# Cross-attention and two feed-forward layers on eight cores: folded weights with x, four wide dummies, denominators ahead of value products, leaf parts on GpSimd

## The chip, the cores and the metric

The kernel runs on one Trainium2 chip, the same program on each of its 8 cores; core b takes batch element b, and the cores exchange nothing. The metric is the device time in microseconds of the slowest core. The compute engines of a core are TensorE (PE, with its weight loads PEld), VectorE (DVE), ScalarE (ACT) and GpSimd (POOL); SyncE (SP) issues most DMAs. Each engine works off its own instructions in the order in which they are written; between engines there are semaphores only.

## What is computed

Per batch element: a stream x of 128 tokens by 128 features, and a context of 120 tokens. Four residual steps follow each other, each on the normalised stream `ln(x)`:

```python
x = x + xattn0(ctx, ctx, ln(x))    # 16 heads of width 8, softmax over 120 context tokens, then Wo, bo
x = x + moe(ln(x))                 # 2 shared and 16 routed experts, the 4 largest router weights count, gelu
x = x + xattn1(ln(x), ctx, mask)   # one head of width 128, masked softmax, biases on q, k, v, out
x = x + fff(ln(x))                 # three hard tree networks (q, k, v): 4 node decisions pick one of 16 leaves,
                                   # leaf MLP of width 64 with biases b1, b2; then softmax(q k') v over the tokens
```

In the tree networks the bias `b2` of the chosen leaf is added; the kernel multiplies a one-hot of the leaf with a table of `b2`.

## The kernel before

All work of a core is one pass over 128 tokens; there is no loop over tiles. The order is written out by hand, one block per engine, and every hand-over is a named semaphore. Products are 128 by 128 in float32, so one instruction of the program shows as two in the trace; dummies in float16 (`warm`, L558) show as one. PSUM has eight banks, named anew in each stage.

**Head.** `px` (x transposed), `x_sb`, `heads` (the small query and key weights) and `pk` (the context transposed) are loaded. TensorE runs six dummies of 512 columns, then folds the query and key weight into one block-diagonal matrix (L610; VectorE masks it into `bd`, L402), centres x (L615) and forms the queries (L619). VectorE spreads the context into four head groups (`ctxpad`, L398), takes the row statistics (L404 to L408), GpSimd the power −1/2 (L257), and TensorE spreads that over the columns (L563).

**First attention.** `scores()` (L568) and `scoresT()` (L575) build the scores in both orientations; VectorE takes the row maxima (`negmax`, L414), `less_max(j)` (L582) subtracts those of head group j in PSUM, ScalarE takes the exponential (`probT`, L316). `denominators(j)` and `values(j)` (both L590) sum the four groups into two banks; their reciprocal (`rden`, L422) and the product `onT` (L425) follow the last of them. The output product (L665, L666) adds `onT` times the folded output weight `cvoc` to the bank that already holds the centred x (L659 to L661).

**Mixture of experts.** `x1cT` is the centred stream, L673 the router, L684 the up products (the pair numbered RAW works on the stream that is not yet normalised), L394 the normalised stream, L447 the gate, L348 gelu, L460 the gated hidden parts, L712 the down products, L473 the new stream `x2`. Between these stand products that prepare the second attention from the context (L647, L649, L669, L670, L674, L675, L703), with copies on ScalarE.

**Second attention.** L725 are the scores, L731 and L735 the same transposed less the row maximum `s1max`, L363 the exponential, L738 to L740 denominator and mix.

**Tree networks.** L751 the nodes, L746 the leaf up products, L768 the counts that give the one-hot `taken`, L774 the down products. Ahead of these the table of `b2` is split into three bfloat16 parts (`lpart`, `lres`), so that a bfloat16 product with the one-hot loses nothing: two steps on VectorE ahead of x2 (L466, L468), one on ScalarE (L356), one on VectorE (L489). The rest (L800 to L808, L551) is the last attention.

Of the kernel before, what the change touches and what calls it, by code (L numbers as in the profile page):

```python
# [16 lines left out]
ALU = mybir.AluOpType  # L17
# [5 lines left out]
DM = D + 1  # L23
# [22 lines left out]
X_T, X_BO, X_END = 0, 128, 129  # L46
# [8 lines left out]
P_K, P_B, P_C, P_V, P_M = 0, 120, 240, 248, 376  # L55
# [3 lines left out]
def build(nc: bass.Bass, x, headw, packx, packk, packb, packc, half, mask, maskT, up0, down0, w1, w2, leafb, out):  # L59
    stack = ExitStack()  # L60
    with stack:
# [3 lines left out]
        def sem(name):  # L65
# [5 lines left out]
        x_sb, heads = sb("x_sb", [T, D]), sb("heads", [HD, D + HD])  # L71
# [33 lines left out]
        ltanh, lless, linv = sb("ltanh", [T, EXPERTS]), sb("lless", [T, EXPERTS]), sb("linv", [T, EXPERTS])  # L105
        lsum, lrec = sb("lsum", [T, 1]), sb("lrec", [T, 1])
# [20 lines left out]
        lres, ldown = sb("lres", [128, NETS, D]), lpart[PARTS - 1]  # L127
        right, taken = sb("right", [NETS * NODES, T], F16), sb("taken", [128, NETS, T], BF16)
# [10 lines left out]
        s_x, s_wh, s_px, s_pk, s_half, s_pb, s_pc, s_mask = (  # L139
            sem(n + "_loaded") for n in ("x", "head_weights", "packx", "packk", "half", "packb", "packc", "mask"))  # L140
# [3 lines left out]
        s_const, s_cm0, s_cen, s_bm0, s_bm, s_id0, s_id, s_mi0, s_zero, s_tiny = (  # L144
            sem("minushalf_ready"), sem("centring_filled"), sem("centring"), sem("blocks_filled"), sem("blocks"), sem("identity_filled"), sem("identity"),
            sem("minus_identity_filled"), sem("zero_ready"), sem("tiny_ready"))
        s_vp, s_op, s_pad = sem("value_pad"), sem("one_pad"), sem("context_pad")
        s_fold, s_bd, s_xc0p, s_xc0, s_xqp, s_xq, s_rb0, s_xqn = (
            sem("folded"), sem("folded_blocks"), sem("x0_centredT_psum"), sem("x0_centredT"), sem("queries_psum"), sem("queries"),
# [18 lines left out]

        s_cp, s_cpr, s_mk, s_vomp, s_vom = (
# [25 lines left out]
        WARM0, WARM1 = bank[3], bank[1]  # L195
# [14 lines left out]
        def _(sp):  # L210
            sp.dma_start(heads[:, :], headw).then_inc(s_wh, 16)
            sp.dma_start(pk[:, :], packk).then_inc(s_pk, 16)
            sp.wait_ge(s_px, 16)
            sp.dma_start(pb[:, :], packb).then_inc(s_pb, 16)
            sp.dma_start(pc[:, :], packc).then_inc(s_pc, 16)
            sp.dma_start(down0_sb[:, :, :], down0).then_inc(s_down0, 16)
            sp.dma_start(mask_sb[:, :], mask.broadcast_to([128, S2])).then_inc(s_mask, 16)
            sp.dma_start(maskT_sb[:, :], maskT).then_inc(s_maskT, 16)
            sp.dma_start(up0_sb[:, :], up0).then_inc(s_up0, 16)
            sp.dma_start(leafb_sb[:, :, :], leafb).then_inc(s_leafb, 16)  # L220
# [8 lines left out]
        def _(pool):  # L229
# [10 lines left out]
            pool.memset(blocks[:, :, :], 1.0).then_inc(s_bm0, 1)  # L240
# [13 lines left out]
            pool.memset(minushalf[:, :], -0.5).then_inc(s_const, 1)  # L254
            pool.wait_ge(s_const, 1)
# [4 lines left out]
            pool.memset(vpad[:, :], 0.0).then_inc(s_vp, 1)  # L260
            pool.memset(onepad[:, :], 0.0).then_inc(s_op, 1)

            def slots(pad):

                return bass.AP(pad, 0, [list(pad[:, :].ap[0]), [136, GROUPS], [32, PER], [1, HD]])

            pool.wait_ge(s_op, 1)
            pool.memset(slots(onepad), 1.0).then_inc(s_op, 1)
            pool.wait_ge(s_pb, 16)
            pool.wait_ge(s_vp, 1)  # L270
# [33 lines left out]
        def _(act):  # L304
# [596 lines left out]
```

## Time and profile before

| what | value |
|---|---|
| median of 3 runs | 50.21 us (49.98 to 50.41) |
| the profiled execution | 50.58 us |
| span of its slowest core (core 4) | 48.6 us |
| spans of all cores | 44.6 to 48.6 us |
| TensorE matmul busy on core 4 | 42.5 us, 87% of the span |
| weight loads, VectorE, ScalarE, GpSimd | 32.4, 23.4, 18.9, 14.4 us |

The busy time of TensorE counts dummies too, and ends of matmuls are modelled, so that 87% is not work that has to be done. The kernel is as fast as the slowest of eight cores that do the same work, so core 4 is the one to read, and a core with a short span shows what the same instructions can take. Line numbers such as L568 are lines of the kernel before.

### The profile page before, as it was taken

How to read it: one execution, taken by the hardware profiler on the slowest of the kernel's cores; microseconds unless marked ns; L12 is line 12 of the kernel's file. 1: busy time of each engine (PE TensorE's matmuls, PEld its weight loads, DVE VectorE, ACT ScalarE, POOL GpSimd, SP SyncE). 2: the span in 40 equal slices, each digit the busy share in tenths (PEclk: the TensorE clock that was granted, in tenths of full speed). 3: DMA queues.
4: the chain of work that ended last, by engine and by line, in shares of the span. 5: the costliest groups of instructions: out<-in, count | busy, mean ns of one | idle time of the engine just before them, and what ended most of it. 6: DMA issues, size and time to landing. Idle time of an engine off the chain costs nothing.

```text
span 48.6 us, 984 instructions; the slowest of 8 cores (44.6 to 48.6 us)
## 1 busy us (share of the span) xinstructions
PE 42.5 (87%) x362; PEld 32.4 (67%) x362; DVE 23.4 (48%) x67; ACT 18.9 (39%) x56; POOL 14.4 (30%) x40
## 2 busy tenths in 40 slices
PE   1999899999899999697999989999999999996300
PEld 1318666688667748686996434688899999993100
DVE  0001902395020282268998655554989695821200
ACT  0640250004469911346999423000080999025000
POOL 3870089800000000659000190034009099100000
PEclk9999999999999999999999999999999999999999
DMA  0447997399999989870000000000000000000010
GB/s 0 71 61 179 250 251 218 81 342 290 328 354 303 354 307 395 293 283 40 10 13 0 0 0 7 0 0 0 0 7 0 0 0 0 0 0 0 13 52 2
DMA packets 2028, 5.47 MB, mean 113 GB/s; under 512 B 607, under 2 KB 1383, under 8 KB 1767
## 3 DMA queue, kind: packets, MB, share of 16 engines
q1 hardware_dynamic: 1735, 5.28, 35.9%
q10 hardware_dynamic: 288, 0.13, 1.0%
q8 instruction: 3, 0.05, 0.4%
q14 instruction: 2, 0.02, 0.1%
HBM read 5.34 MB, written 0.07 MB: 111 GB/s over the span
## 4 chain that ended last, share of the span: by engine, by line
PE 80%; DVE 5%; ACT 4%; issue 3%; POOL 1%; DVEq 0%
PE bank L746 12%; PE bank L774 11%; PE bank L558 11%; PE bank L590 5%; PE bank L684 5%; PE bank L568 4%; PE bank L712 4%; PE bank L575 4%; PE bank L582 3%; PE bank L563 2%; PE bank L619 2%; PE bank L610 1%; PE bank L647 1%; ACT probT L316 1%; POOL rstd L233 1%
## 5 line engine op out<-in xcount | busy, mean ns | idle before, releaser
L558 PE MATMUL bank<-zero 128*128 128x128 f16 (+1 forms) x40 | 9.4, 350 | 1.0 <-DVE zero L396 1.0
L233 POOL TENSOR_TENSOR rstd<-ve,minushalf 128x1 f32<-128x1 f32 x3 | 1.7, 571 | 18.0 <-ACT square L328 10.1
L558 PEld LDWEIGHTS bank<-zero 128*128 128x128 f16 x40 | 4.1, 121 | 2.8 <-issue 1.5
L301 POOL TENSOR_TENSOR hid<-biased,taken 128x512 f32<-128x512 f32 x3 | 3.9, 1299 | 4.3 <-ACT biased L373 4.3
L373 ACT ACTIVATE biased<-bank,pc 128x128 f32<-128x128 f32 x8 | 2.3, 367 | 6.2 <-PE bank L746 6.2
L316 ACT ACTIVATE probT<-bank 120x512 f32<-120x512 f32 x4 | 2.3, 597 | 5.4 <-PE bank L582 5.4
L746 PE MATMUL bank<-x3nT,w_sb 128*128 128x128 f32 x32 | 4.2, 280 | 0.0
L746 PEld LDWEIGHTS bank<-x3nT,w_sb 128*128 128x128 f32 x32 | 3.8, 192 | 0.1
L774 PE MATMUL bank<-hid,w_sb 128*128 128x128 f32 x32 | 3.8, 277 | 0.0
L774 PEld LDWEIGHTS bank<-hid,w_sb 128*128 128x128 f32 x32 | 3.7, 192 | 0.0
L414 DVE TENSOR_REDUCE negmax<-bank 128x4 bf16<-128x480 f32 x4 | 2.4, 650 | 1.5 <-PE bank L568 1.5
L575 PEld LDWEIGHTS bank<-xqn,ctxpad 32*120 32x120 f32 x32 | 2.0, 319 | 0.9 <-issue 0.5
L398 DVE TENSOR_TENSOR ctxpad<-pk 128x480 f32<-128x480 f32 x1 | 0.7, 659 | 3.7 <-DMA pk<-in_packk 3.7
L373 ACT ACTIVATE biased<-scaled,pc 128x128 f32<-128x128 f32 x8 | 2.4, 405 | 0.0
L774 PE MATMUL bank<-w_sb,hid 128*128 128x128 f32 x16 | 2.3, 276 | 0.0
L684 PE MATMUL bank<-x1nT,up_sb 128*128 128x128 f32 x14 | 2.0, 282 | 0.3 <-DVE x1nT L394 0.3
L533 DVE SCALAR_TENSOR_TENSOR hid<-biased,taken 128x512 f32<-128x512 f32 x2 | 2.2, 1092 | 0.1
L746 PE MATMUL bank<-x3cT,w_sb 128*128 128x128 f32 x16 | 2.2, 281 | 0.0
L746 PEld LDWEIGHTS bank<-x3cT,w_sb 128*128 128x128 f32 x16 | 2.0, 195 | 0.2 <-issue 0.2
L684 PEld LDWEIGHTS bank<-x1nT,up_sb 128*128 128x128 f32 x14 | 1.7, 191 | 0.5 <-DVE x1nT L394 0.5
L774 PEld LDWEIGHTS bank<-w_sb,hid 128*128 128x128 f32 x16 | 2.0, 191 | 0.0
L568 PE MATMUL bank<-ctxpad,xq 32*128 32x480 f32 x8 | 2.0, 1083 | 0.0
(206 smaller groups left out, 86.0 us busy)
## 6 DMA issues: line engine op xcount, KB each, us to landing
w_sb<-in_w SPq DMA_DIRECT2D x2, 1536.0 KB, 14.5
down_sb<-in_down SPq DMA_DIRECT2D x1, 576.0 KB, 6.7
up_sb<-in_up SPq DMA_DIRECT2D x1, 576.0 KB, 8.0
pc<-in_packc SPq DMA_DIRECT2D x1, 301.5 KB, 4.3
pb<-in_packb SPq DMA_DIRECT2D x1, 193.0 KB, 3.7
leafb_sb<-in_leafb SPq DMA_DIRECT2D x1, 192.0 KB, 7.9
half_sb<-in_half SPq DMA_DIRECT2D x1, 96.0 KB, 8.8
px<-in_packx ACTq DMA_DIRECT2D x1, 64.5 KB, 1.8
```

The costliest lines, as they stand in the source:

```text
L301: pool.tensor_tensor(hid[:, 4 * g:4 * g + 4, :], biased[:, 4 * g:4 * g + 4, :], taken_of(g), ALU.mult).then_inc(s_hp, 1)
L316: act.activation(probT[:, j, :], SCT[j][0:S2, :], ACT.Exp, scale=SCALE).then_inc(s_p, 1)
L373: last = act.activation(biased[:, k, :], src, ACT.Relu, bias=pc[:, C_B1 + k:C_B1 + k + 1])
L414: dve.tensor_reduce(negmax[:, j, :], SC[j][:, 0:PER * S2].rearrange("t (p k) -> t p k", k=S2), AX.X, ALU.max, negate=True).then_inc(s_nm, 1)
L533: dve.scalar_tensor_tensor(hid[:, 4 * g:4 * g + 4, :], biased[:, 4 * g:4 * g + 4, :], 0.0, taken_of(g), ALU.max, ALU.mult).then_inc(s_hv, 1)
L558: pe.matmul(where[:, 0:cols], zero[:, :].broadcast_to([128, 128]), zero[:, :].broadcast_to([128, cols]), start=True, stop=True, skip_group ...
L568: pe.matmul(SC[j][:, 0:PER * S2], xq[32 * j:32 * j + 32, :], ctxpad[32 * j:32 * j + 32, :, :].rearrange("d p k -> d (p k)"), start=True, s ...
L575: pe.matmul(SCT[j][0:S2, p * T:(p + 1) * T], ctxpad[32 * j:32 * j + 32, p, :], xqn[32 * j:32 * j + 32, :], start=(p == 0), stop=False, til ...
L590: last = pe.matmul(dst[32 * p:32 * p + 32, 0:T], pad[:, at:at + 32], probT[:, j, p * T:(p + 1) * T], start=(j == 0), stop=(j == GROUPS - 1 ...
L684: last = pe.matmul(UP[i][:, (c - c0) * T:(c - c0 + 1) * T], up0_sb[:, c * 128:(c + 1) * 128], src[:, :], start=True, stop=True)
L746: last = pe.matmul(fup(g)[:, i * T:(i + 1) * T], w1_sb[:, c * 128:(c + 1) * 128], src[:, :], start=True, stop=True)
L774: return pe.matmul(FACC[net][:, 0:128], *((w, act) if net < 2 else (act, w)), start=start, stop=stop)
```

## The change

The query and key weights come as columns of `px` instead of a load of their own, and the fold becomes a product over 128 rows (the mask `blocks` holds 1/16). Four wide dummies stand ahead of it instead of six. Constant fills move from GpSimd to the start of VectorE. `x_sb` is issued by SyncE behind `pk`, and the later loads wait for `pk` as well as `px`; the leaf table is loaded ahead of the expert weights. `ctxpad` is built behind the statistics of x.

All value products stand behind the last denominators; the products of x go ahead of them; the context products go behind the output product, and the last of them into the second attention. The leaf parts are split by six GpSimd instructions. The router's weights go through `chosen` and `linv - 0.5` (a constant factor that the division by their sum removes), and their sum is taken later. Many dummies go.

```diff
@@ SyncE
-            sp.dma_start(heads[:, :], headw).then_inc(s_wh, 16)
             sp.dma_start(pk[:, :], packk).then_inc(s_pk, 16)
+            sp.dma_start(x_sb[:, :], x).then_inc(s_x, 16)
             sp.wait_ge(s_px, 16)
+            sp.wait_ge(s_pk, 16)
             sp.dma_start(pb[:, :], packb).then_inc(s_pb, 16)
             sp.dma_start(pc[:, :], packc).then_inc(s_pc, 16)
+            sp.dma_start(leafb_sb[:, :, :], leafb).then_inc(s_leafb, 16)
+            sp.dma_start(up0_sb[:, :], up0).then_inc(s_up0, 16)
             sp.dma_start(down0_sb[:, :, :], down0).then_inc(s_down0, 16)
...
@@ GpSimd
+            pool.wait_ge(s_leafb, 16)
+            pool.tensor_copy(lpart[0][:, :, :], leafb_sb[:, :, :]).then_inc(s_leaf, 1)
+            pool.wait_ge(s_leaf, 1)
+            pool.tensor_scalar(lres0[:, :, :], lpart[0][:, :, :], pb[:, B_P0:B_P0 + 1], None, ALU.mult).then_inc(s_leaf, 1)
...
             pool.wait_ge(s_mask, 16)
             pool.tensor_scalar(mscale[:, :], mask_sb[:, :], SCALE, None, ALU.mult).then_inc(s_mk, 1)
             pool.tensor_scalar(mneg[:, :], mask_sb[:, :], -NEG, NEG, ALU.mult, ALU.add).then_inc(s_mk, 1)
+            rstd_of(1)
+            pool.wait_ge(s_linv, 1)
+            pool.tensor_scalar(lexp[:, :], linv[:, :], -0.5, None, ALU.add).then_inc(s_lexp, 1)
@@ ScalarE, behind the last gelu
-            act.wait_ge(s_leaf, 2)
-            act.activation(lpart[1][:, :, :], lres[:, :, :], ACT.Copy).then_inc(s_leaf, 1)
+            act.wait_ge(s_mT, 2)
+            act.wait_ge(s_cp, 6)
+            act.activation(ccol[:, :], CTXP[0:S2, P_C:P_C + 1], ACT.Identity, scale=mscaleT[:, :], bias=mnegT[:, :]
+                           ).then_inc(s_ccol, 1)
+            act.activation(voT[:, :], CTXP[:, P_V:P_V + S2], ACT.Identity, bias=pc[:, C_BO:C_BO + 1]).then_inc(s_cpr, 1)
             act.wait_ge(s_xcTp, 1)
             act.activation(x2T[:, :], XT2[:, 0:T], ACT.Copy).then_inc(s_xcT, 1)
@@ VectorE
-            dve.wait_ge(s_pk, 16)
-            dve.tensor_tensor(ctxpad[:, :, :], ...
+            dve.memset(onepad[:, :], 0.0).then_inc(s_zeros, 1)
+            dve.memset(vpad[:, :], 0.0).then_inc(s_zeros, 1)
+            dve.memset(minusid[:, :], 0.0).then_inc(s_zeros, 1)
...
+            dve.wait_ge(s_px, 16)
+            dve.tensor_copy(wqrow[:, :, :], px[:, None, X_WQ:X_WQ + HD].broadcast_to([128, HEADS, HD])).then_inc(s_wq, 1)
...
@@ TensorE, head
-            warm(6)
-            pe.wait_ge(s_wh, 16)
-            pe.matmul(FOLD[:, 0:D], heads[:, 0:D], heads[:, None, D:D + HD].broadcast_to([HD, HEADS, HD]), start=True, stop=True
+            warm(4)
+            pe.wait_ge(s_wq, 1)
+            pe.matmul(FOLD[:, 0:D], wqrow[:, :, :].rearrange("p h e -> p (h e)"),
...
```

**TensorE up to the output product.** The rows below are TensorE's instructions in order of the program, first those before, from the last context product to the output product. `onepad` marks denominators, `vpad` value products, `zero` dummies, `cen` the centring matrix.

```order
L649 MATMUL bank7<-cen,pc 128x128
L590 MATMUL bank4<-probT,onepad 32x128 x4
L652 MATMUL bank6<-cen,cvoT 128x129
L590 MATMUL bank5<-probT,vpad 32x128 x4
L590 MATMUL bank4<-probT,onepad 32x128 x4
L590 MATMUL bank5<-probT,vpad 32x128 x4
L558 MATMUL bank3<-zero 128x512 x2
L659 MATMUL bank0<-epsrow 128x1
L660 MATMUL bank0<-cen,xb 128x129
L661 MATMUL bank1<-xb,cen 128x128
L558 MATMUL bank3<-zero 128x128 x4
L665 MATMUL bank0<-cvoc,onT 128x129
```

And with the change, from the third `less_max` on:

```order
L590 MATMUL bank2<-diag,negmax 120x128 x4
L649 MATMUL bank6<-pb 128x128
L590 MATMUL bank3<-diag,negmax 120x128 x4
L598 MATMUL bank4<-probT,onepad 32x128 x8
L654 MATMUL bank6<-cen,cvoT 128x129
L655 MATMUL bank1<-xb,cen 128x128
L598 MATMUL bank4<-probT,onepad 32x128 x4
L598 MATMUL bank5<-probT,vpad 32x128 x16
L662 MATMUL bank6<-cen,pc 128x128
L566 MATMUL bank3<-zero 128x128
L665 MATMUL bank0<-cvoc,onT 128x129
L666 MATMUL bank1<-onT,cvoc 128x128
```

The three context products and the wide dummies are gone from here; the products of x (two of them earlier than these rows, one behind `cvoT`) stand ahead of the last denominators, and the sixteen value products stand together behind them.

**TensorE around x2.** Before, from the down products of the experts to the denominator of the second attention:

```order
L712 MATMUL bank1<-down0_sb,gated 128x128 x8
L558 MATMUL bank7<-zero 128x512 x2
L721 MATMUL bank0<-ident,x2 128x128
L558 MATMUL bank7<-zero 128x512 x2
L725 MATMUL bank2<-aKm,x2T 128x120
L726 MATMUL bank1<-x2T,cen 128x128
L563 MATMUL bank3<-ident,rstd 128x128
L558 MATMUL bank7<-zero 128x512
L731 MATMUL bank4<-x2nT,aKm 120x128
L558 MATMUL bank7<-zero 128x512
L735 MATMUL bank4<-minusid,s1max 120x128
L558 MATMUL bank7<-zero 128x512 x2
```

With the change:

```order
L708 MATMUL bank1<-down0_sb,gated 128x128 x8
L714 MATMUL bank7<-pc,kT1 120x1
L715 MATMUL bank7<-vT1,pc 128x120
L718 MATMUL bank0<-ident,x2 128x128
L566 MATMUL bank6<-zero 128x512
L722 MATMUL bank2<-aKm,x2T 128x120
L723 MATMUL bank1<-x2T,cen 128x128
L571 MATMUL bank3<-ident,rstd 128x128
L728 MATMUL bank7<-cen,voT 120x129
L730 MATMUL bank4<-x2nT,aKm 120x128
L733 MATMUL bank4<-minusid,s1max 120x128
L566 MATMUL bank6<-zero 128x512
```

Two context products (`kT1`, `vT1`) stand ahead of the transposition of x2 and one (`voT`) ahead of the transposed scores; of the eight wide dummies in the rows before (x2 counts two) two are left.

**GpSimd between the value pad and the mask products.** Before:

```order
L271 COPY vpad<-pb 120x4x4x8
L273 MEMSET minusid 128x128
L275 AFFINE_SELECT minusid<-minusid 128x128
L277 MEMSET ones 128x128
L278 MEMSET vom 120x1
L233 TENSOR_TENSOR rstd<-ve,minushalf 128x1
L282 TENSOR_SCALAR mscale<-mask_sb 128x120
L283 TENSOR_SCALAR mneg<-mask_sb 128x120
L286 TENSOR_TENSOR aKm<-aK,mscale 128x120
```

With the change:

```order
L272 COPY vpad<-pb 120x4x4x8
L275 AFFINE_SELECT minusid<-minusid 128x128
L279 CAST lpart0<-leafb_sb 128x384
L281 TENSOR_SCALAR lres0<-lpart0,pb 128x384
L283 TENSOR_TENSOR lres<-lres0,leafb_sb 128x384
L285 CAST lpart1<-lres 128x384
L287 TENSOR_SCALAR lres0<-lpart1,pb 128x384
L289 TENSOR_TENSOR lpart2<-lres0,lres 128x384
L291 TENSOR_SCALAR mscale<-mask_sb 128x120
L292 TENSOR_SCALAR mneg<-mask_sb 128x120
L237 TENSOR_TENSOR rstd<-ve,minushalf 128x1
L295 TENSOR_SCALAR lexp<-linv 128x16
```

The power of the second normalisation (`rstd<-ve`) stood behind constant fills, and now stands behind the six leaf instructions, which wait for the leaf table, and behind the two mask products, which wait for the mask.

## Rows read from the trace of the kernel before

**Rows 1.** The view of the cores: span and mean granted clock.

```profile
core 0: 44.9 us, clock 1.000
...
core 4: 48.6 us, clock 1.000
```

**Rows 2.** Timeline, core 4, head: start, us, engine, line, tiles, [wait before].

```profile
1.20 0.46 ACTq L306 DMA_DIRECT2D x_sb<-in_x  x1
...
3.01 0.43 SPq L215 DMA_DIRECT2D pc<-in_packc  x1
...
4.64 0.66 DVE L398 TENSOR_TENSOR ctxpad<-pk 128x480 f32<-128x480 f32 x1 [3.71 <-DMA pk<-in_packk]
...
5.34 0.43 SPq L220 DMA_DIRECT2D leafb_sb<-in_leafb  x1
...
5.42 0.28 DVE L404 BATCH_NORM_STATS2 stats<-x_sb 128x6 f32<-128x128 f32 x1
...
7.28 1.98 PE L568 MATMUL bank<-ctxpad,xq 32*128 32x480 f32 x8
...
9.04 1.93 PE L575 MATMUL bank<-xqn,ctxpad 32*120 32x128 f32 x32
...
10.90 0.68 PE L582 MATMUL bank<-diag,negmax 128*120 128x128 bf16 x4
```

**Rows 3.** The same view of core 0: the two score products.

```profile
6.39 1.09 PE L568 MATMUL bank<-ctxpad,xq 32*128 32x480 f32 x8
...
7.30 1.05 PE L575 MATMUL bank<-xqn,ctxpad 32*120 32x128 f32 x32
```

**Rows 4.** DMA issues of core 4: line, KB, us to landing.

```profile
pc<-in_packc SPq DMA_DIRECT2D x1, 301.5 KB, 4.3
leafb_sb<-in_leafb SPq DMA_DIRECT2D x1, 192.0 KB, 7.9
...
x_sb<-in_x ACTq DMA_DIRECT2D x1, 64.0 KB, 3.6
```

**Rows 5.** Chain that ended last, core 4, in order of time: start, us, what.

```profile
12.36 0.65 PE bank L590 x16
...
14.83 0.64 PE bank L647 x4
...
16.47 0.79 PE bank L590 x24
17.27 0.54 PE bank L558 x2
```

**Rows 6.** Timeline of core 4 around the output product L665.

```profile
17.11 0.96 DVE L422 RECIPROCAL rden<-bank 128x128 f32<-128x128 f32 x1 [0.31 <-PE bank L590]
...
18.18 0.29 DVE L425 TENSOR_TENSOR onT<-bank,rden 128x128 f32<-128x128 f32 x1
...
18.82 0.44 PE L665 MATMUL bank<-cvoc,onT 128*128 128x129 f32 x2
```

**Rows 7.** Timeline of core 4 from there to the second stream x2 (L473).

```profile
19.75 0.57 POOL L233 TENSOR_TENSOR rstd<-ve,minushalf 128x1 f32<-128x1 f32 x1 [10.11 <-ACT square L328]
...
21.92 0.29 DVE L394 TENSOR_TENSOR x1nT<-x1cT,bank 128x128 f32<-128x128 f32 x1 [0.34 <-PE bank L563]
...
25.79 0.62 DVE L468 SCALAR_TENSOR_TENSOR lres<-lpart,pb,leafb_sb 128x384 f32<-128x384 bf16 x1
...
26.56 0.35 DVE L473 SCALAR_TENSOR_TENSOR x<-bank,lrec,x1s 128x128 f32<-128x128 f32 x1 [0.15 <-PE bank L712]
```

**Rows 8.** Timeline of core 4 in the second attention.

```profile
28.98 0.27 DVE L487 TENSOR_REDUCE s1max<-s 128x1 bf16<-128x120 f32 x1
...
29.66 0.22 PE L735 MATMUL bank<-minusid,s1max 128*120 128x128 bf16 x1
```

**Rows 9.** Core 6, stretch: us; busy PE, PEld, DVE, ACT, POOL; clock.

```profile
4.00:8.00 4.00, 2.49 (x20) 1.75 (x23) 1.68 (x6) 0.96 (x3) 1.51 (x3) 0.91 0.95 220
```

**Rows 10.** The view of tile hid: ns min/median/max on GpSimd.

```profile
L301 POOL TENSOR_TENSOR hid<-biased,taken x3: 1157/1164/1577, 36.4 to 40.0; 128x512 f32<-128x512 f32 x3
```

More of the change, by code:

```diff
@@ L54, with build @@
 C_END = C_B1 + NETS * CH
-P_K, P_B, P_C, P_V, P_M = 0, 120, 240, 248, 376
+P_C, P_V, P_M = 0, 128, 256
 H_END = NETS * 128
-def build(nc: bass.Bass, x, headw, packx, packk, packb, packc, half, mask, maskT, up0, down0, w1, w2, leafb, out):
+def build(nc: bass.Bass, x, packx, packk, packb, packc, half, mask, maskT, up0, down0, w1, w2, leafb, out):
     stack = ExitStack()
@@ L105, in build @@
         ltanh, lless, linv = sb("ltanh", [T, EXPERTS]), sb("lless", [T, EXPERTS]), sb("linv", [T, EXPERTS])
+        chosen = sb("chosen", [T, EXPERTS])
         lsum, lrec = sb("lsum", [T, 1]), sb("lrec", [T, 1])
@@ L305, in _ @@
             act.dma_start(px[:, :], packx).then_inc(s_px, 16)
-            act.dma_start(x_sb[:, :], x).then_inc(s_x, 16)
             act.wait_ge(s_xc0p, 1)
@@ L443, in _ @@
             dve.wait_ge(s_linv, 1)
-            dve.tensor_scalar(lexp[:, :], linv[:, :], 2.0, -1.0, ALU.mult, ALU.add).then_inc(s_lexp, 1)
-            dve.wait_ge(s_lexp, 1)
-            dve.wait_ge(s_rest, 1)
-            dve.scalar_tensor_tensor(gate[:, :, :], rest[:, :, None].broadcast_to([T, EXPERTS, SHARE]), GONE / 2,
-                                     lexp[:, :, None].broadcast_to([T, EXPERTS, SHARE]), ALU.is_lt, ALU.mult).then_inc(s_gate, 1)
+            dve.wait_ge(s_chosen, 1)
+            dve.scalar_tensor_tensor(gate[:, :, :], linv[:, :, None].broadcast_to([T, EXPERTS, SHARE]), -0.5,
+                                     chosen[:, :, None].broadcast_to([T, EXPERTS, SHARE]), ALU.add, ALU.mult).then_inc(s_gate, 1)
             dve.wait_ge(s_mraw, 1)
@@ L452, in _ @@
                               rb1[:, None, :].broadcast_to([128, 2, T]), ALU.mult).then_inc(s_mscaled, 1)
-            dve.tensor_reduce(lsum[:, :], lexp[:, :], AX.X, ALU.add).then_inc(s_lsum, 1)
-            dve.wait_ge(s_lsum, 1)
-            dve.reciprocal(lrec[:, :], lsum[:, :]).then_inc(s_lrec, 1)
             dve.wait_ge(s_gsp, 1)
@@ L660, in _ @@
             pe.matmul(X1[:, 1:DM + 1], xb[:, :], cen[:, :], start=False, stop=False, skip_group_check=True)
-            pe.matmul(XT1[:, 0:T], cen[:, 0:D], xb[:, :], start=True, stop=False, skip_group_check=True)
-            warm(4, WARM0, 128)
+            less_max(2)
+            pe.wait_ge(s_pb, 16)
+            pe.matmul(CVO_P[:, 0:D], pb[:, B_WO:B_WO + 128], pb[:, B_WV:B_WV + 128], start=True, stop=True).then_inc(s_cvop, 1)
+            less_max(3)
+            denominators(1)
+            denominators(2)
@@ new lines, in _ @@
+            pe.wait_ge(s_cvoT, 1)
+            pe.matmul(CVO_P[:, 128:128 + DM], cvoT[:, :], cen[:, :], start=True, stop=True).then_inc(s_cvop, 1)
+            pe.matmul(XT1[:, 0:T], cen[:, 0:D], xb[:, :], start=True, stop=False, skip_group_check=True)
+            denominators(3)
+            pe.wait_ge(s_vp, 1)
+            for j in range(GROUPS):
+                values(j)
+            pe.wait_ge(s_cvoc, 1)
+            pe.wait_ge(s_pc, 16)
+            pe.matmul(CVO_P[:, 256:256 + D], pc[:, C_AQ:C_AQ + 128], cen[:, 0:D], start=True, stop=True).then_inc(s_aqp, 1)
@@ L675, in _ @@
-            pe.matmul(CTXP[:, P_V:P_V + S2], pc[:, C_AO:C_AO + 128], vT1[:, :], start=True, stop=True).then_inc(s_cp, 1)
             def moe_up(i, src):
@@ L691, in _ @@
             spread(RB1, 1).then_inc(s_rb, 1)
-            warm(2, WARM1, 128)
+            pe.wait_ge(s_cpr, 3)
+            pe.matmul(CTXP[:, 0:S2], aqc[:, :], kT1[:, :], start=True, stop=True).then_inc(s_cp, 1)
+            pe.matmul(CTXP[:, 128:128 + S2], pc[:, C_BQ:C_BQ + 1].broadcast_to([128, 128]), kT1[:, :], start=True, stop=True
+                      ).then_inc(s_cp, 1)
             pe.wait_ge(s_xn, 1)
@@ L881, in _layout @@
     return cores
-ORDER = ("x", "headw", "packx", "packk", "packb", "packc", "half", "mask", "maskT", "up0", "down0", "w1", "w2", "leafb")
+ORDER = ("x", "packx", "packk", "packb", "packc", "half", "mask", "maskT", "up0", "down0", "w1", "w2", "leafb")
 def kernel(**inputs):
```

173 lines of the change are left out of this document (75 added, 98 removed).

## The prediction

> **What bounds the kernel now.** I read the view of the cores first [rows 1]: the same program takes 44.9 us on core 0 and 48.6 us on core 4, so the time is set by a slow core, and only what shortens core 4 counts. Its chain of waits runs through TensorE nearly all the way. That does not make TensorE's work the bound: the stretches differ, and I went through them in order of time.
>
> *Head, up to the first `less_max` at 10.90* [rows 2]. The two score products L568 and L575 take 1.98 and 1.93 us here and 1.09 and 1.05 us on core 0 [rows 3]. Both cores' rows say clock 1.00 for this, yet the durations lie a factor of 1.8 apart, which is that of the engine's two levels, 1.2 and 2.4 GHz; I take core 4 to be still at the lower. Ahead of them the statistics L404 start at 5.42 although `x_sb` landed at 1.20 + 3.6 = 4.80 [rows 2, 4]: VectorE was at `ctxpad`, which waited for `pk` until 4.64, and then at `bd`.
>
> *From 10.90 to the output product L665 at 18.82* [rows 2, 6], 7.92 us. TensorE works through other people's products: value groups and context products stand ahead of the last denominators, and once `onT` is ready (18.18 + 0.29 = 18.47) L665 still waits 0.35 us for dummies and the products of x.
>
> *From there to x2 at 26.56* [rows 7], 7.74 us. The power is ready at 19.75 + 0.57 = 20.32, but `x1nT` starts at 21.92, since the spread of the power stands behind products for the second attention. x2 itself waited 0.15 us for the down products: TensorE again, with VectorE close behind (its second leaf part ends at 26.41).
>
> *After x2* the wait that I can name is 0.41 us between the row maximum (28.98 + 0.27 = 29.25) and L735 at 29.66 [rows 8], where a wide dummy runs. From the denominators of the second attention on nothing is changed.
>
> **The change part by part**, on core 4.
>
> A, head. `ctxpad` no longer stands ahead of the statistics, so these can start as x lands, 4.85 instead of 5.42, and power, spread and scores follow by the same steps: −0.55 on the start of L568. The fold now waits for `px` and a copy on VectorE, but loses two wide dummies ahead of it on TensorE; it has to be done by the time the power is, and has over 1 us for that. The gain is nothing if `x_sb`, now second on SyncE's queue behind `pk`, lands that much later, and 0.9 us if L568 comes as early as on core 0 (6.39, [rows 3]). I take −0.55. For the clock I take nothing: core 4 was at the lower level through both score products with six dummies, so four can cost it nothing; if it rose ahead of them, −1.77 (the sums of rows 2 and 3).
>
> B, to the output product. Ahead of the last denominators go three value groups, 0.79/3 = 0.26 to 0.65/2 = 0.33 us each [rows 5], some 0.9, and three context products, 0.64 for two [rows 5], so 0.95; the short dummies that go I leave as a bound. In come the three products of x, which fill TensorE between the wide dummies' end (17.81) and L665 (18.82), at most 1.0 [rows 5, 6]. Net −0.9. Behind the denominators the reciprocal (0.96) and `onT` follow as before; sixteen value products of 4 × 0.26 = 1.05 run beside the reciprocal, which is their cover and just long enough; at 0.33 a group they would end 0.25 later than it. One context product and a short dummy fit in the rest. The 0.35 us that L665 waits now goes. B = −0.9 − 0.35 = −1.25; bounds −0.8 (values late, and L665 still waiting a little) and −1.7 (products of x cheaper, dummies gone). The last exponential does not hold this up: its `less_max` has fewer products ahead of it than now.
>
> C, to x2. The spread goes right behind the power, with two first-stage context products, the router and two up products ahead of it, all of which fit into the 1.5 us between L665 and the power's end. `x1nT` then starts some 0.45 us behind 20.32, where today it is 1.60 behind: −1.15. From `x1nT` on one context product less on TensorE, and in the router one VectorE instruction less, but two (the replacement and `chosen`) now stand behind `x1nT`: I put +0.1 on the gate. C = −1.05; bounds −0.7 (the gate late by two such instructions and more) and −1.2. This needs VectorE free 1 us earlier at x2: the leaf part that ends at 26.41 must be off it, as it is. So the move of the leaf parts brings nothing by itself and pays for C.
>
> D, second attention. With the dummy gone L735 follows the row maximum: −0.35. Two copies now stand ahead of `x2T` on ScalarE, whose wait I put at 0.05; the three moved products fill what the dummies filled. D = −0.3; bounds −0.4 and 0.
>
> E, the leaf parts on GpSimd. Before `rstd_of(1)` its queue now holds the wait for the leaf table, six instructions of 384 columns, the wait for the mask, and two mask products. `packc` lands at 3.01 + 4.3 = 7.3 today, the leaf table, behind two loads of 576 KB, at 5.34 + 7.9 = 13.24 [rows 2, 4]; it now follows `packc` directly. Between those two landings 1344 KB came in 5.9 us; 192 KB of it are 0.85, and I add 0.3 for the wait for `pk`: 8.5 (estimate). The hidden products of 512 columns take 1.16 to 1.58 us [rows 10]; 384 columns by the same rate 0.87, six 5.2, and the mask products 1.0 at most together. GpSimd is free at 14.7. It is wanted at 19.75 − 0.55 − 1.25 = 17.95: 3.2 us to spare, so E = 0. Below nothing it cannot go, since what leaves VectorE and ScalarE waited for nobody. All other new fills and copies on VectorE lie ahead of the landing of `px`.
>
> Sum: −0.55 − 1.25 − 1.05 − 0.3 = −3.15. The profiled execution took 50.58 us, 0.37 more than the median; from it 47.4, from the median of 50.21 **47.0**, which I take, as that is what a run will be compared with.
>
> **The rivals.**
>
> R1, the clock falls. Fewer dummies leave TensorE emptier around x2. Core 6 shows what an empty stretch does: with matmuls busy for 2.49 of the 4 us from 4.0 on, its granted clock was 0.91 there [rows 9], so it fell to the lower level within it, before the scores. If the slowest core falls once, it pays what the two score products differ by between cores 4 and 0, 1.77 us: 48.8. Against it: by B to D that stretch also gets shorter and takes in three real products, so its share of real work rises. The Trainium skill (TensorE: Matmul & The Clock Gate, the part on the clock gate) says that the lower level is the engine's default and that activity lifts it, which speaks against taking dummies out; by that rule the time would be R1's, and core 6 agrees with it.
>
> R2, the clock rises early. The denser start (fold, centring, ten short dummies, queries, with scores 0.55 us sooner) may lift a slow core before its score products: another −1.77, 45.2. Against it: two wide dummies fewer, and a gap while VectorE copies the weights.
>
> R3, GpSimd becomes the bound; this one ends slower. Its queue is strictly in order, so a late leaf table or slow leaf products hold the power of the second normalisation, and behind it everything. At the leaf table's old landing, 13.24, and 1.58 for each product [rows 10], GpSimd is free at 13.24 + 9.5 + 1.0 = 23.7, 5.8 us after it is wanted: 47.0 + 5.8 = 52.8. It begins to cost from 17.95 on and makes the kernel slower from 17.95 + 3.15 = 21.1 on; the old landing with my 5.2 gives 19.4 and so 48.5. For it: the spread from 1.16 to 1.58 us is that of GpSimd working beside VectorE. The Trainium skill (Advanced Engine Details and Errata, VectorE Performance Modes) says that GpSimd shares VectorE's second port and the two can block each other; by it the longer figure would hold, and the rows agree that such products stretch. Against it: in the time of the leaf parts VectorE mostly reads PSUM, and both landing and price would have to be at their worst.
>
> R4, the head brings nothing and the value products outlast the reciprocal: the sum of the weak ends, −0.8 − 0.7 = −1.5, 48.7.
>
> **How the numbers follow.** Forecast, with its terms somewhere between their ends: 0.76. R1 0.08, R2 0.06, R3 0.07 (over half of it slower than before), R4 0.03. The strong ends add up to −0.9 − 1.7 − 1.2 − 0.4 = −4.2, 46.0; the weak ones to 48.7. The range 45.7 to 48.8 takes in the forecast and most of R1; it leaves out most of R2 and R3. Faster by over 1% (about what a measurement of this kernel can tell from no change): all but the worse part of R3, 0.05, and combinations of R1 with R4, 0.91; within 1% 0.04; slower 0.05.
>
> **What would show it.** A: on the slowest core the statistics start right at the landing of `x_sb`, and the scores by 6.9. B: from the first `less_max` to the output product 6.7 us instead of 7.92, the value products ending with the reciprocal, and no wait of the output product on TensorE. C: `x1nT` within 0.6 us of the power's end; x2 waiting for the down products, not for VectorE; 6.7 us from output product to x2. D: L735's successor right behind the row maximum. E: GpSimd idle ahead of its second power. R1 would show as a granted clock below 1.00 between 20 us and the end. The prediction is wrong above all if the slowest core is slow for a reason that none of this touches, as a load that lands late on it, or if the power of the second normalisation waits for GpSimd's own queue.

## The result, and the profile after

The changed kernel takes **46.78 us** (46.72 to 46.82) beside 50.31 of the kernel before on the same chip, a ratio of 0.928 (0.920 to 0.936). Forecast were 47.0 us, and 45.7 to 48.8. The profiled execution took 46.80 us, with a span of 44.9 on its two slowest cores; each line of the view of the cores gives the span and the mean granted clock, as in [rows 1]:

```profile
core 0: 44.9 us, clock 1.000
core 1: 44.9 us, clock 0.983
core 2: 43.5 us, clock 0.990
...
core 5: 43.2 us, clock 1.000
```

I compare core 0 with core 4 of before. Its timeline from the first load to the output product (start, us, engine, line, tiles, wait ahead of it) answers to [rows 2, 6]:

```profile
2.98 0.36 DVE L413 COPY wqrow<-px 128x128 f32<-128x128 f32 x1 [0.72 <-DMA px<-in_packx]
...
4.22 0.29 DVE L416 TENSOR_TENSOR bd<-bank,blocks 128x128 f32<-128x128 f32 x1 [0.89 <-PE bank L620]
...
4.81 0.29 DVE L418 BATCH_NORM_STATS2 stats<-x_sb 128x6 f32<-128x128 f32 x1 [0.29 <-DMA x_sb<-in_x]
...
5.42 0.65 DVE L424 TENSOR_TENSOR ctxpad<-pk 128x480 f32<-128x480 f32 x1
...
5.66 0.83 POOL L268 TENSOR_TENSOR rstd<-ve,minushalf 128x1 f32<-128x1 f32 x1 [1.97 <-DVE ve L422]
...
6.95 1.98 PE L576 MATMUL bank<-ctxpad,xq 32*128 32x480 f32 x8
...
8.71 1.93 PE L583 MATMUL bank<-xqn,ctxpad 32*120 32x128 f32 x32
...
10.57 0.68 PE L590 MATMUL bank<-diag,negmax 128*120 128x128 bf16 x4
...
15.24 1.06 PE L598 MATMUL bank<-probT,vpad 120*32 120x128 f32 x32
...
15.49 0.96 DVE L439 RECIPROCAL rden<-bank 128x128 f32<-128x128 f32 x1 [0.31 <-PE bank L598]
...
16.55 0.29 DVE L442 TENSOR_TENSOR onT<-bank,rden 128x128 f32<-128x128 f32 x1
...
16.90 0.49 PE L665 MATMUL bank<-cvoc,onT 128*128 128x129 f32 x2
```

The same view from there to the end answers to [rows 7, 8]:

```profile
17.88 0.58 POOL L237 TENSOR_TENSOR rstd<-ve,minushalf 128x1 f32<-128x1 f32 x1 [1.69 <-ACT square L338]
...
18.77 0.27 PE L571 MATMUL bank<-ident,rstd 128*128 128x128 f32 x1
...
19.15 0.29 DVE L404 TENSOR_TENSOR x1nT<-x1cT,bank 128x128 f32<-128x128 f32 x1 [0.19 <-PE bank L571]
...
23.70 0.35 DVE L485 SCALAR_TENSOR_TENSOR x<-bank,lrec,x1s 128x128 f32<-128x128 f32 x1 [0.79 <-PE bank L708]
...
25.51 0.34 DVE L496 SCALAR_TENSOR_TENSOR s<-bank,rstd,cmask 128x120 f32<-128x120 f32 x1 [0.73 <-POOL rstd L237]
...
25.91 0.29 DVE L404 TENSOR_TENSOR x2nT<-x2T,bank 128x128 f32<-128x128 f32 x1
...
26.37 0.28 DVE L499 TENSOR_REDUCE s1max<-s 128x1 bf16<-128x120 f32 x1 [0.17 <-issue]
...
26.71 0.27 PE L733 MATMUL bank<-minusid,s1max 128*120 128x128 bf16 x1
...
27.01 0.37 ACT L373 ACTIVATE p1T<-bank,ccol 120x128 f32<-120x128 f32 x1 [0.67 <-PE bank L733]
...
27.52 0.46 PE L738 MATMUL bank<-p1T,ones 120*128 120x128 f32 x2 [0.33 <-ACT p1T L373]
...
42.62 0.35 DVE L559 SCALAR_TENSOR_TENSOR out_sb<-bank,p2rec,x3full 128x128 f32<-128x128 f32 x1 [1.44 <-PE bank L808]
```

`out_sb` starts 2.85 us sooner than on core 4 of before (45.47). By stretches: −0.33 to the scores, nothing in them (3.62 to the first row-maximum product in both), −1.59 to the output product, −0.94 to x2, and nothing behind it. The span fell by 3.7, 0.85 more, of which 0.8 is the store of the output: it landed 2.4 us behind its issue on core 4 and 1.6 on core 0. That is the store's own scatter (core 1 of after has 2.4 too, and five cores of before have 1.6).

Totals are set by whichever core has the worst head, but most stretches behind it repeat on all cores. The table gives the difference of two rows' starts, as the typical core has it (range over cores where it is over 0.03; names of experiments below):

| from, to | before | after | values_between | context_first | spread_late | leaf_on_vector |
|---|---|---|---|---|---|---|
| first row-maximum product, `rden` | 5.96 (to 6.21) | 4.67 (to 4.92) | 5.29 | 5.40 | 4.67 | 4.67 (one core 4.92) |
| `rden`, output product | 1.71 | 1.41 | 1.41 | 1.41 | 1.41 | 1.41 |
| output product, `x1nT` | 3.10 | 2.25 (two cores 2.35 and 2.50) | 2.25 | 2.25 | 2.78 | 2.25 |
| `x1nT`, x2 | 4.65 | 4.55 | 4.55 | 4.55 | 4.55 | 4.72 |
| x2, sums L738 | 3.77 | 3.82 | 3.82 | 3.82 | 3.82 | 3.77 |
| sums, `out_sb` | 15.13 | 15.10 | 15.10 | 15.10 | 15.11 | 15.10 |

### The profile page after: what moved, and what is told of

Read it like the earlier page. It is cut to its first block, busy times and chain, and to the rows that moved or that the text cites. A ratio compares the mean times of both kernels' runs of the same rounds, so it can differ in the third digit from the quotient of the medians.

```text
span 44.9 us, 951 instructions; the slowest of 8 cores (43.2 to 44.9 us)
## 1 busy us (share of the span) xinstructions
PE 39.0 (87%) x343; PEld 31.2 (69%) x343; DVE 23.4 (52%) x70; ACT 18.6 (41%) x55; POOL 19.2 (43%) x42
## 4 chain that ended last, share of the span: by engine, by line
PE 67%; DVE 9%; DMA 8%; ACT 3%; POOL 3%; issue 3%; SPq 1%; DVEq 0%; POOLq 0%
PE bank L746 13%; PE bank L774 12%; DMA x_sb<-in_x 8%; PE bank L679 5%; PE bank L576 4%; PE bank L708 4%; PE bank L583 4%; PE bank L598 3%; PE bank L590 2%; DVE rden L439 2%; PE bank L571 2%; POOL rstd L268 2%; ACT probT L327 1%; POOL rstd L237 1%; PE bank L665 1%
## 5 line engine op out<-in xcount | busy, mean ns | idle before, releaser
L566 PE MATMUL bank<-zero 128*128 128x128 f16 (+1 forms) x21 | 5.3, 368 | 1.0 <-DVE zero L406 1.0
L566 PEld LDWEIGHTS bank<-zero 128*128 128x128 f16 x21 | 2.5, 138 | 1.7 <-DVE zero L406 1.0
L708 PE MATMUL bank<-down_sb,gated 128*128 128x128 f32 x16 | 2.1, 281 | 0.0
L583 PE MATMUL bank<-xqn,ctxpad 32*120 32x128 f32 x32 | 1.9, 416 | 0.0
```

The source lines that it names most:

```text
L566: pe.matmul(where[:, 0:cols], zero[:, :].broadcast_to([128, 128]), zero[:, :].broadcast_to([128, cols]), start=True, stop=True, skip_group ...
L583: pe.matmul(SCT[j][0:S2, p * T:(p + 1) * T], ctxpad[32 * j:32 * j + 32, p, :], xqn[32 * j:32 * j + 32, :], start=(p == 0), stop=False, til ...
L708: last = pe.matmul(Y1[:, 0:D], gated[:, c, :], down0_sb[:, c, :], start=(i == 0 and c == c0), stop=(c == GATED - 1), skip_group_check=True)
```

## The experiments

All start from the changed kernel. First, four parts undone one at a time.

**values_between**

```diff
 denominators(0)
+values(0)
...
 denominators(1)
+values(1)
 denominators(2)
...
+values(2)
 denominators(3)
-for j in range(GROUPS): values(j)
+values(3)
```

> The changed kernel, with each group of value products right behind its denominators again. My theory (the chain runs through TensorE to the last denominators, and the value products hide behind the reciprocal only when they stand behind them): three groups of 0.26 us come back onto the chain, so from the first row-maximum product to the output product 6.05 us (6.3 on a core that still runs at the lower clock there) become 6.8 to 7.1, all later stages stay, and the run is 0.8 us slower than the changed kernel, 47.6. Rival (the gain of this stretch came from the dummies and context products that left it, and the value products have to be done before the normalised output anyway): the stretch stays within 0.15 us, 46.8.

46.84 us, ratio 0.934 (0.923 to 0.944): the total tells nothing, the stretch does. It grew by 0.62 and gave nothing back. The theory holds, at 0.21 us a group instead of 0.26. That is what a further group adds in a run, too: four value groups take 1.06 us in the changed kernel, where one group of this shape takes 0.43, so (1.06 − 0.43)/3 = 0.21.

**context_first**

```diff
 denominators(1)
+for i, w in ((0, C_AK), (1, C_AV)): pe.matmul(CTXP ...)
 denominators(2)
...
-for i, w in ((0, C_AK), (1, C_AV)): pe.matmul(CTXP ...)
 pe.wait_ge(s_xcT, 1)
```

> The changed kernel, with the two key and value products of the context ahead of the third denominators again instead of behind the output product. My theory (TensorE is full from the output product to the normalised x1, so these products cost the same on either side): +0.44 us from the first row-maximum product to the output product, and 0.3 to 0.44 us less from there to x2, where the spread of the power comes sooner; in all 0 to +0.15, 46.8 to 46.95. Rival (behind the output product they are hidden by the power on GpSimd, so the move brought all of their time): +0.44 ahead, nothing back, 47.2.

46.84 us, 0.934 (0.925 to 0.944). Both were wrong in size and mine in kind: +0.73 ahead of `rden`, nothing back behind the output product. There TensorE waits 0.38 us for the copy of x1 in this kernel, a gap that the two products fill in the changed one. TensorE ahead of the last denominators, on core 2 here:

```profile
11.46 0.43 PE L598 MATMUL bank<-probT,onepad 120*32 120x128 f32 x8
...
11.81 0.70 PE L654 MATMUL bank<-pk,pc 128*128 128x120 f32 x4
...
12.45 0.42 PE L598 MATMUL bank<-probT,onepad 120*32 120x128 f32 x8
```

and on core 2 of the changed kernel, where both groups stand together:

```profile
12.34 0.68 PE L598 MATMUL bank<-probT,onepad 120*32 120x128 f32 x16
```

From 11.46 to 12.87 are 1.41 us, against 0.68, so the two products cost 0.73 between groups of 32 columns. In the run of full products behind the output product they are 0.44 of the changed kernel's chain (core 0; start, us, what):

```profile
17.61 0.44 PE bank L668 x4
```

**spread_late**

```diff
+pe.matmul(CTXP ... aqc, kT1); pe.matmul(CTXP ... C_BQ, kT1)
 pe.wait_ge(s_r, 1)
 spread(RB1, 1)
-pe.matmul(CTXP ... aqc, kT1); pe.matmul(CTXP ... C_BQ, kT1)
```

> The changed kernel, with the spread of the first power behind the two second context products again instead of ahead of them. My theory (normalised x1 waits for the spread alone, and TensorE does these products while VectorE normalises): normalised x1 0.44 us later against the output product, and x2 0.3 to 0.44 later, since TensorE now idles while VectorE normalises; 47.1 to 47.2. Rival (TensorE's sum of work sets the stretch, whatever its order): x2 within 0.1 us, 46.8.

47.33 us, 0.948 (0.939 to 0.957): `x1nT` 0.53 later, and x2 by the same. The order of the spread counts, not TensorE's sum of work.

**leaf_on_vector**

```diff
-pool: six leaf instructions ahead of the mask products
+dve:  tensor_copy(lpart[0]); scalar_tensor_tensor(lres)   # behind x1s
+act:  activation(lpart[1])                                # behind the load of exp
+dve:  scalar_tensor_tensor(lpart[2])                      # behind s1max
```

> The changed kernel, with the leaf parts on VectorE and ScalarE again, in the places that they had, and GpSimd without them. My theory (they bring nothing by themselves, but would now stand ahead of x2 on VectorE, and on ScalarE ahead of the copies that the second attention needs): x2 0.3 us later (VectorE: 0.30 + 0.62 us of leaf work behind the copy of x1, ending past the down products) up to 0.8; total 47.1 to 47.6; the second power waits as before for the square alone. Rival 1 (VectorE has room for them): no change, 46.8. Rival 2 (GpSimd's leaf work beside VectorE is what costs, since both engines stretch): faster, the reductions of the row maxima and the reciprocal shorter by 0.05 to 0.3 us each, 46.3 to 46.6.

47.27 us, 0.943 (0.933 to 0.952). x2 comes 0.17 later, under what I expected, and 0.05 come back behind it: +0.12 in all, which the total can't tell from the scatter of the heads. So the leaf parts were worth little by themselves, as forecast, and as cover for C less than I had put.

Then the rivals' mechanisms.

**leaf_table_late**

```diff
-sp.dma_start(leafb_sb ...)     # behind packc
 sp.dma_start(up0_sb ...)
...
 sp.dma_start(maskT_sb ...)
+sp.dma_start(leafb_sb ...)
```

> The changed kernel, with the load of the leaf table back behind both 576 KB loads and the masks on the queue. My theory (GpSimd's queue is in order, so the second power waits for the table, six leaf products of 5.9 us together and two mask products of 0.8): the table lands at 12.5 to 13.3, GpSimd is free at 19.3 to 20.1 where it is wanted at 16.5 to 17.9, so the power and all behind it come 2 to 3 us later, on all cores at nearly the same time, 48.8 to 49.8. Rival (the product of the leaf parts has time enough, since nobody needs it before 33 us, and GpSimd's products run faster when VectorE is quiet): under 0.5 us later, 46.8 to 47.3.

53.32 us (52.19 to 53.6), slower than the kernel before and beyond my 2 to 3 us. GpSimd and the spread on core 7, and its stretches (us; busy time of PE, PEld, DVE, ACT, POOL; granted clock; DMA):

```profile
14.69 0.50 POOL L279 CAST lpart<-leafb_sb 128x384 bf16<-128x384 f32 x1 [7.10 <-DMA leafb_sb<-in_leafb]
...
21.55 0.58 POOL L237 TENSOR_TENSOR rstd<-ve,minushalf 128x1 f32<-128x1 f32 x1
...
22.18 0.32 PE L571 MATMUL bank<-ident,rstd 128*128 128x128 f32 x1 [4.01 <-POOL rstd L237]
```

```profile
20.00:24.00 4.00, 1.80 (x10) 1.62 (x11) 1.65 (x10) 0.82 (x4) 2.44 (x6) 0.89 0.64 227
24.00:28.00 4.00, 4.00 (x27) 4.00 (x26) 2.04 (x8) 2.89 (x6) 1.12 (x3) 0.68 0.00 0
```

Output product to `x1nT` takes 6.47 us on this core (6.47 to 8.04 over the cores) instead of 2.25, as the table lands at 14.7 and GpSimd's queue is in order. TensorE idles 4.01 us, its granted clock falls, to a mean of 0.68 in the next stretch, though TensorE is busy all through it, and `x1nT` to x2 takes 6.07 instead of 4.55. That is R3 (+4.2), and behind it R1 at 1.5 us (1.25 to 2.25 over the cores), beside the 1.77 that the prediction had for one fall.

**dummy_back**

```diff
+warm(1, WARM2)
 pe.wait_ge(s_ax, 1)
 pe.matmul(S1T ... s1max, minusid)
```

> The changed kernel, with one wide dummy product ahead of the row-maximum product of the second attention again. My theory (the row-maximum product stands behind it): that product starts 0.2 to 0.35 us later and so does all that follows, x2 to the sums 4.0 to 4.2 us instead of 3.82, 47.0 to 47.1. Rival (the dummy kept TensorE ready, and what its removal brought is paid back in slower starts of later products): the product 0.2 to 0.35 later, but the sums' product starts 0.05 instead of 0.14 us behind its exponential, so x2 to the sums within 0.15 us of 3.82, 46.8.

46.91 us (46.13 to 47.34). The product starts 0.41 behind the row maximum's start instead of 0.34, and 0.05 of that come back behind it: x2 to the sums 3.85 instead of 3.82. The dummy costs 0.03 here, not the 0.35 for which D counted it.

**dense_head**

```diff
-warm(4)
+warm(5)
...
-warm(5, cols=128)      # behind the centred x
+warm(2)
...
-warm(5, cols=128)      # behind the queries
+warm(1)
```

> The changed kernel, with a fifth wide dummy product at the start, two wide ones for the five short ones behind the centred x, and one wide one for the five short ones behind the queries, so that TensorE has fewer gaps before the scores. My theory (the slowest cores still do both score products at the lower clock because TensorE was too empty ahead of them): on most cores the first score product takes 1.09 instead of 1.98 us and the second 1.05 instead of 1.93, the first row-maximum product of the slowest core comes 1 to 1.7 us sooner, and the time falls to 45.3 to 46.0. Rival 1 (when the clock rises does not hang on these gaps): score products of 1.98 on about half of the cores, the same time, 46.7 to 46.9. Rival 2 (the wide dummies stand in the way of the fold and the queries): scores 0.2 to 0.5 us later on every core, 47.0 to 47.3.

46.49 us, from 45.1 to 48.33: two executions at 45.1 and 45.2, two at 47.8 and 48.3, so no interval. In each of the two long ones two cores stand out, with spans of 45.9 to 46.6 us beside 42.4 to 43.2 on the others, one of the two at a mean granted clock of 0.963. In the profiled one the first score product takes 1.09 us on seven of eight cores (1.39 on the other), where in the changed kernel five of eight have 1.88 to 1.98. My reason, the gaps, stands untested against a rival, the width of the dummies, since the edit changes both. On core 2 TensorE was busy for 4.87 of the 5.40 us from 1.0 to 6.4 in both kernels, but this sum hides the difference: the fifth dummy fills a gap ahead of the fold, as the stretch from 1.0 to 3.4 shows (busy time of PE first), in the changed kernel and here:

```profile
1.00:3.40 2.40, 1.87 (x4) 0.41 (x5) 1.43 (x6) 1.28 (x1) 1.88 (x9) 1.00 0.33 85
```

```profile
1.00:3.40 2.40, 2.31 (x6) 0.58 (x6) 1.50 (x6) 1.28 (x1) 1.88 (x9) 1.00 0.32 85
```

By 5.07 this core is at the higher level (the queries L627 take 0.46 us instead of 0.77), so the same work is done sooner and the gaps come later. And on core 1 R3 appears, as the head now outruns GpSimd:

```profile
15.08 0.19 ACT L338 ACTIVATION_READ_ACCUMULATOR square<-bank 128x1 f32 x1
...
16.01 0.29 POOL L292 TENSOR_SCALAR mneg<-mask_sb 128x120 f32<-128x120 uint8 x1
16.27 0.58 POOL L237 TENSOR_TENSOR rstd<-ve,minushalf 128x1 f32<-128x1 f32 x1
```

The power follows the mask products instead of the square, and output product to `x1nT` takes 2.95.

**pad_on_gpsimd**

```diff
+pool.tensor_tensor(ctxpad ...)    # ahead of the first power
...
-dve.tensor_tensor(ctxpad ...)     # behind ve
```

> The changed kernel, with the padded context made by GpSimd ahead of its first power instead of by VectorE beside it. My theory (the power took 0.84 us instead of 0.56 because VectorE made the padded context in just that time): the power takes 0.56 us, the scores start 1.0 us behind its start instead of 1.29, and the time falls by 0.27 to 46.5. Rival 1 (the power is longer for another reason, as the value of its input or the order of its engine): 0.84 as before, 46.8. Rival 2 (GpSimd takes 1.3 us or more for the 480 columns and is late for the power): the power starts up to 0.5 us later on cores where packk lands late, 47.0 to 47.3.

47.15 us (45.79 to 48.52). The power takes 0.56 us on all cores, so the first part of my theory holds, but the spread then stands behind short dummies, and the scores start 1.25 behind the power's start instead of 1.29. On cores 3 and 4 the statistics started at 5.76, on the others by 4.47. There VectorE's copy of the weights, 0.23 to 0.34 us on the rest, met GpSimd's fills and then its product (core 3):

```profile
3.21 1.46 DVE L416 COPY wqrow<-px 128x128 f32<-128x128 f32 x1 [0.96 <-DMA px<-in_packx]
...
3.61 0.98 POOL L267 TENSOR_TENSOR ctxpad<-pk 128x480 f32<-128x480 f32 x1
```

It ended at 4.67, just behind the product's end at 4.59. In the changed kernel, where no product follows, core 3 has a copy that ends just behind the last of GpSimd's fills:

```profile
3.18 0.54 DVE L413 COPY wqrow<-px 128x128 f32<-128x128 f32 x1 [0.93 <-DMA px<-in_packx]
...
3.44 0.19 POOL L265 MEMSET onepad<- 120x128 f32 x1
```

**one_more_on_vector**

```diff
 dve.memset(zero ...)
+dve.memset(spare[:, :], 0.0)
```

> The changed kernel, with one more clearing of a single unused column near the start of VectorE's queue, where nobody waits. My theory (the 0.26 us that the row maximum of the second attention comes late hang on how many instructions stand ahead of it on VectorE, since they are gone where one fewer stands there and half gone where two more do): the start of s to the start of the row maximum changes from 0.86 to another of the values seen, 0.60 or 0.73, and x2 to the sums from 3.82 by the same. Rival (they hang on VectorE's idle time or on what GpSimd does beside it): 0.86 and 3.82 as before.

46.31 us in a single run. The row maximum starts 1.02 behind s, a value not seen before, and x2 to the sums takes 4.05. The gap has moved by one instruction, from the row maximum to `x2nT` (core 2):

```profile
24.92 0.34 DVE L498 SCALAR_TENSOR_TENSOR s<-bank,rstd,cmask 128x120 f32<-128x120 f32 x1 [0.73 <-POOL rstd L238]
...
25.74 0.29 DVE L405 TENSOR_TENSOR x2nT<-x2T,bank 128x128 f32<-128x128 f32 x1 [0.47 <-PE bank L573]
25.94 0.27 DVE L501 TENSOR_REDUCE s1max<-s 128x1 bf16<-128x120 f32 x1
```

The wait is put down to the spread L573, which had long been done (24.89 + 0.32). So VectorE pauses at a place in its own stream. With one instruction fewer (pad_on_gpsimd) s to the row maximum is 0.60 as before, and x2 to the sums 3.63; with the two more of leaf_on_vector `x2nT` is 0.13 late. The trace has one thing beside the pause that moves with it: on every core a load of 8 KB of instructions starts, 0.63 to 0.95 us behind the row maximum in the changed kernel and 0.64 to 0.69 behind `x2nT` here. That points to the fetching of instructions; no run shows it, and the trace does not name the engine that the load is for.

Last, versions to beat both kernels, with the changed kernel beside the first.

**changed_again** (no edit)

> The changed kernel itself, as a base for the kernels beside it on the same chip: 46.7 to 46.9 by both theories, 0.92 to 0.94 of the kernel before.

46.95 us (45.78 to 47.18), 0.928 (0.912 to 0.944): the first result stands.

**dense_and_split** is dense_head and pad_on_gpsimd together, with GpSimd's queue split:

```diff
-pool.tensor_tensor(lpart[2] ...)
-pool.tensor_scalar(mscale ...); pool.tensor_scalar(mneg ...)
 rstd_of(1)
+pool.tensor_scalar(mscale ...); pool.tensor_scalar(mneg ...)
...
 pool.tensor_tensor(cmask ...)
+pool.tensor_tensor(lpart[2] ...)
```

> The changed kernel with the wide dummies of the denser head, the padded context made by GpSimd ahead of its first power, and GpSimd's queue split: the two mask products behind the second power, the last leaf product behind the masked second context. My theory (the head gains by the clock, the padded context stretched the power, and GpSimd's queue is what holds the second power on cores with a quick head): on most cores the scores at 1.09 us each and 0.85 to 1.0 us behind the power's start, the output product to normalised x1 2.25 us on every core (no more 2.7 to 2.95), x2 to the sums 3.63; last result at 39.7 to 40.3 on the core with a usual landing of x, 44.3 to 45.0 in all. Rival (the denser head lets the clock fall or not rise on some cores in other executions, so the gain of the best is lost on the slowest): 46.0 to 47.0.

47.48 us (45.32 to 47.96). Six cores have spans of 42.0 to 42.8; cores 3 and 7, with copies of 1.46 and 1.50 us, have 44.5 and 44.9 and set the time. Output product to `x1nT` is 2.25 on all but core 2, which has 2.57.

**dense_split_ordered** is that with one wait:

```diff
+pool.wait_ge(s_wq, 1)
 pool.tensor_tensor(ctxpad ...)
```

> The kernel of dense_and_split, with GpSimd's padded context made to wait for VectorE's copy of the query weights. My theory (on the two cores with statistics at 5.76, VectorE's copy, 0.23 us elsewhere, took 1.46 because GpSimd's padded context ran beside it until 4.58, and these cores set the time): no core has a copy over 0.6 us, nor statistics behind 4.9 except where x itself lands late; the slowest core's scores by 6.6; 44.6 to 45.4 in all. Rival 1 (the copy is stretched by whatever GpSimd does, its fills too): copies of 1 us or more stay, and 46.8 to 48.0. Rival 2 (the late cores of the other executions have another cause, as the clock after the scores): statistics by 4.9 in the profiled execution, but the median at 46 to 47.5 as in dense_head.

**45.12 us** (44.48 to 45.67), ratio 0.902 (0.894 to 0.909), faster than both kernels (the changed one has 0.928, 0.912 to 0.944, on this chip). In the profiled execution every first score product takes 1.09 us, no copy is over 0.54, output product to `x1nT` is 2.25 on all cores, and the spans lie close:

```profile
core 2: 42.5 us, clock 0.999
core 3: 42.5 us, clock 1.000
core 4: 42.1 us, clock 0.998
```

## Why the prediction came out right, and where its steps missed

The total, 47.0 beside 46.78, came out nearer than its working, and that is in part luck. From core 4 to core 0 the terms make −2.85 us where −3.15 was forecast, while the median fell by 3.53. The rest is in no term. On these two cores it is the store of the output (0.8). The head of the slowest core adds its own scatter: on core 3 of before x landed at 5.26 and the last result came at 45.75, later than on core 4. Of the five terms A, B and D were mis-sized and partly cancel; the numbers of B as written add to −0.85, not −0.9.

*A: −0.33, not −0.55.* On core 0 the statistics start 0.61 sooner, right at the landing of x as forecast. What is lost is in a step costed at nothing: behind the statistics `ctxpad` runs beside GpSimd's power, which takes 0.83 us, and 0.56 in pad_on_gpsimd. A second cause that the prediction did not have holds on other cores: on all but 0 and 6 the statistics wait behind `bd`, since the remark that the fold has over 1 us overlooked that `bd` stands ahead of them on the same engine, and that the copy of the weights ahead of it takes 0.45 to 0.54 us beside GpSimd's fills on four cores, all with statistics at 4.81 or 4.82. The Trainium skill (SBUF — State Buffer, the section on its two separate sides) says that VectorE and GpSimd share a pair of ports by an exclusive lock, and that whichever starts first holds it for its whole instruction. The rows agree that one blocks the other, 0.83 beside `ctxpad` and 1.46 beside GpSimd's product, but the copy waited for more than one instruction: started at 3.21 among the fills, it ended behind a product that started at 3.61.

*B: −1.59, inside its bounds, not −1.25.* The step of the last denominators, "net −0.9", is −1.29; the wait of the output product went as put, −0.30 beside −0.35. The undone parts give 0.62 for the value groups and 0.73 for two context products, where I had 0.9 and 0.64; the same two products are 0.44 in a run of full products, so durations summed from elsewhere miss in both directions. If the two parts add up, they make 1.35, more than the whole step, and what else left or entered (the products of x, the third context product, the dummies) comes to about nothing, where the prediction's sum leaves +0.64 for it. That is where B was too small; no run separates these. The value products run beside the reciprocal and end 0.15 us ahead of it.

*C: −0.94, not −1.05.* The mechanism holds by spread_late (0.53 for two products). `x1nT` starts 0.69 behind the power's end instead of the 0.45 expected: the spread waits behind the router and the raw up products. Against that, the +0.1 put on the gate did not come: `x1nT` to x2 fell by 0.10. x2 waits for the down products, not for VectorE, as forecast.

*D: 0, not −0.3.* Its step was that L735's wait of 0.41 belongs to the dummy. The wait did fall from 0.41 to 0.06 and the gain was gone again: 0.26 went to VectorE's pause ahead of the row maximum, and 0.13 to later starts of the exponential and of the sums' product, which stood 0.05 us behind the exponential while dummies ran ahead of it and 0.14 on an idle TensorE. Even without the pause, in pad_on_gpsimd, the product stands 0.18 behind the row maximum, as TensorE is still at the transposed scores: of the 0.41 only 0.23 was the dummy's. The stretch is then 3.63 instead of 3.77, so 0.14 was there to be had.

*E: 0 on the slowest core, as forecast*, with 1.69 us of idle time ahead of the second power; the products, put at 0.87 each, take 0.50 (two) and 1.00 to 1.26 (four), and the table came at 9.2 instead of 8.5. The cover is thin: on cores 4 and 7, with quick heads, it was gone (2.50 and 2.35 instead of 2.25).

*The rivals.* R1 did not come (clock 1.000 on core 0; on cores 1, 2, 3 and 6 the clock falls only from 42 us on, behind their last results), and its price, 1.77, lies among the 1.25 to 2.25 of leaf_table_late. R2 did not come on the slowest core, but it did on core 4 (1.09) and in part on 5 and 7 (1.33 and 1.18). The Trainium skill (TensorE: Matmul & The Clock Gate, the part on the clock gate) says that activity lifts the clock. The rows of dense_head agree, with the early gap filled and seven of eight cores at 1.09. It is not certain, though: with the same dummies in dense_and_split four of eight have 1.09, two of the others behind late copies. R3 showed its price in leaf_table_late, at 53.3, R1 included, where the prediction had 52.8 at worst.

What stays open: why VectorE pauses there; whether the gap or the width of the dummies counts in dense_head; and why two cores were late in each of its two long executions, which its trace does not hold.

## What to carry to other kernels

Take the terms of a sum from stretches between two rows on every core, since most of them repeat to 0.03 us while the total scatters with the head of the slowest core. The same two products cost 0.73 us among groups of narrow ones, 0.44 in a run of full products, and nothing in a wait. What moves to GpSimd takes its place in a strict queue, and can hold VectorE up wherever the two meet: order the two by a wait, as the last kernel does, for 2 us on the cores concerned.

## What the runs showed of the hardware

- VectorE's copy of 128 columns takes 0.23 us at its shortest; where it is held up by GpSimd it ends about 0.1 us behind the last of GpSimd's instructions in a row: 0.45 to 0.54 us beside fills, 1.46 beside fills and a product of 480 columns.
- VectorE pauses once at a fixed place of its stream: one instruction more ahead moved the pause by one instruction and raised its cost from 0.26 to 0.42 us; with one fewer it does not show, where the next instruction waits for the sums anyway.
- With three wide dummies in the place of ten short ones, and one more at the start, the first score product takes 1.09 us on 7, 4 and 8 of 8 cores (dense_head, dense_and_split, dense_split_ordered), instead of on 1 in the changed kernel.
